# Two graph networks and two expert layers: the preparation of the edge lists in two blocks, and 128-edge halves in the second graph layer

**Profile.** How to read it: one execution, slowest core, us unless ns; L and a number is a source line. 1 busy time by engine, 2 the same in 40 slices (tenths; PEclk the granted TensorE clock), 3 DMA queues, 4 the chain that set the end, 5 groups by cost and what they waited for, 6 DMA issues and landing times. The chain is left out here.

```text
span 3478.1 us, 51218 instructions
## 1 busy us (share of the span) xinstructions
PE 2500.1 (72%) x14080; PEld 1914.7 (55%) x14080; DVE 1343.8 (39%) x4118; ACT 1441.6 (41%) x3690; POOL 2011.4 (58%) x1969
## 2 busy tenths in 40 slices
PE   0156899999999947887036666666666667499997
PEld 0123666678888836776024444444444445488986
DVE  4166889952221142000643444444444435500100
ACT  0025666647650022332354444444444443255553
POOL 0353777777777226663657777777777772033332
PEclk9998999999999958998557667666766768699998
DMA  2574766678888335565367777777777772364232
GB/s 112 191 251 126 209 202 206 206 226 257 269 257 244 123 119 186 181 208 171 104 186 203 202 198 202 202 205 204 206 203 201 205 201 61 124 179 131 37 84 62
DMA packets 314743, 620.94 MB, mean 179 GB/s; under 512 B 82206, under 2 KB 128685, under 8 KB 309777
## 3 DMA queue, kind: packets, MB, share of 16 engines
q1 hardware_dynamic: 207409, 343.11, 30.1%
q0 software_dynamic: 101360, 268.76, 29.2%
q10 hardware_dynamic: 5728, 6.11, 0.5%
HBM read 451.74 MB, written 170.90 MB: 179 GB/s over the span
## 5 line engine op out<-in xcount | busy, mean ns | idle before, releaser
L608 POOL DMA_INDIRECT agg_r_rows<-h_table,parts_and_x x856 | 869.1, 1015 | 296.1 <-issue 218.8
L657 PE MATMUL agg_r_sums<-agg_r_rows,agg_r_onehot 128*128 128x257 f32 x1712 | 703.2, 559 | 389.8 <-DVE agg_r_rows L629 343.6
L657 PEld LDWEIGHTS agg_r_sums<-agg_r_rows,agg_r_onehot 128*128 128x128 f32 x1712 | 430.4, 275 | 645.4 <-issue 581.5
L1412 POOL DMA_INDIRECT rl_buf<-r_table,kinds x608 | 634.4, 1043 | 249.3 <-issue 170.4
L629 DVE TENSOR_TENSOR agg_r_rows<-agg_r_rows,agg_r_rel 128x514 f32<-128x514 f32 x428 | 298.5, 697 | 657.6 <-DMA agg_r_rows<-h_table,parts_and_x 655.6
L575 ACT ACTIVATE agg_r_gap<-iota,parts_and_x 128x128 f32<-128x128 f32 x856 | 295.1, 392 | 496.5 <-PE agg_r_sums L657 470.9
L1782 PE MATMUL f_pH<-f_xT,f_w 128*128 128x128 f32 x2816 | 359.4, 287 | 74.5 <-DMA f_w<-in_L_ffn_w 52.9
L1782 PEld LDWEIGHTS f_pH<-f_xT,f_w 128*128 128x128 f32 x2816 | 343.8, 201 | 106.2 <-DMA f_w<-in_L_ffn_w 57.7
L1134 PE MATMUL ly_acc<-parts,matrix 128*128 128x256 bf16 x1250 | 342.0, 274 | 0.0
L1133 PE MATMUL ly_acc<-parts,matrix 128*128 128x256 bf16 x1250 | 340.2, 272 | 0.0
L1132 PE MATMUL ly_acc<-parts,matrix 128*128 128x257 bf16 (+1 forms) x1250 | 340.0, 272 | 0.0
(11 more groups left out here) (394 smaller groups left out, 3404.2 us busy)
## 6 DMA issues: line engine op xcount, KB each, us to landing
agg_r_rel<-relation_rows SPq DMA_DIRECT2D x428, 260.0 KB, 3.0
relation_rows<-rl_buf SPq DMA_DIRECT2D x304, 260.0 KB, 4.5
f_w<-in_L_ffn_W SPq DMA_DIRECT2D x28, 1024.0 KB, 5.0
f_w<-in_L_ffn_w SPq DMA_DIRECT2D x38, 512.0 KB, 5.8
relation_rows<-f_rr_buf POOLq DMA_DIRECT2D x60, 260.0 KB, 2.8
agg_r_rows<-h_table,parts_and_x POOLq DMA_INDIRECT x856, 3.4
ly_zin<-zh SPq DMA_DIRECT2D x50, 256.0 KB, 4.8
zh<-ly_out SPq DMA_DIRECT2D x50, 256.0 KB, 2.7
```

The costliest lines, as they stand in the source:

```text
L608: pool.indirect_dma_start(rows[:, n % SLOTS, t, :], None, table, bass.IndirectOffsetOnAxis(ap=indices[:, t:t + 1], axis=0)).then_inc(s_row ...
L657: last = nc.tensor.matmul(sums[:, n % BANKS, 0:used], onehot[:, n % BANKS, t, :], rows[:, n % SLOTS, t, 0:used], start=t == 0, stop=t == 1)
L1412: pool.indirect_dma_start(self.buf[:, n, g, :], None, self.table, bass.IndirectOffsetOnAxis(ap=self.c.kinds[:, at:at + 1], axis=0)).then_i ...
```

**Timings so far.**

| what | us |
|---|---|
| median of 3 runs | 3487.85 (3473.99 to 3497.01) |
| profiled execution, and its span | 3479.88, span 3478.1 |
| `edge_blocks` starts (its first load is issued) | 99.01 |
| `gnn0_start` starts (its first VectorE instruction) | 187.76 |
| reload of `a_start`, and first instruction of `matrix_and_layers` | 277.33, 279.27 |
| last instruction of `matrix_and_layers` on VectorE, then the reload's first load | 1218.43, 1221.77 |
| `aggregate`: first gather; last add into `acc` | 1765.92, 2900.51 |
| GpSimd busy, DMA share, granted clock of TensorE, 2200 to 2400 us | 153.66, 0.73, 0.69 |
| the same, 99 to 185 us | 38.77, 0.65, 1.00 |

**Computes.**

```python
x = x + _L0_gnn_ref(_layernorm(x), [src, dst], ...)   # 3 layers: z = (segment_sum(h[src], dst) / deg) @ Wl + b + h @ Wr, then norm, relu, + h
x = x + _L0_ffn_ref(_layernorm(x)[None], ...)[0]      # 16 experts, top 2
# _L1_gnn_ref, for each edge, with r_uv = relation_emb[edge_type]:
m = clifford_linear(h[src] * r_uv, msg_w, msg_b)
gate = sigmoid(r_uv @ gate_w.T + gate_b)
m = m * gate * max(deg_src[src] * deg_dst[dst], 1.0) ** -0.5
h_agg = segment_sum(m, dst)
h_out = clifford_linear(h + h_agg, upd_w, upd_b)
x = x + h_out
x = x + _L1_ffn_ref(_layernorm(x)[None], ...)[0]      # 8 experts, top 2
```

**Modification.**

- The relation table, the small block and `prepare_edges` are one block. Their scratch lies in the room that the matrix takes later (`Arena`). `x` is loaded in it by ScalarE's queue, right after the edges.
- The edges are read back from DRAM only when they had to be put in order. In this input they are in order.
- `group_tables` becomes the tail of `edge_blocks`. `a_start` and the group tables stay on the chip; two blocks that reload tables are gone, and `norm_and_gate` loads the index tables beside its work. `edge_blocks` waits for its lists before it issues other loads.
- `h_table` isn't stored in `gnn0_start` any more.
- 16 of the 40 relation tiles gathered in `edge_blocks` move to `matrix_and_layers`.
- In `aggregate` each half (128 edges) has a node tile, a sum in PSUM and an add of its own. Borders take 24 halves, so 12 more blocks and not 24; 416 blocks for 428. A relation load fills each half from 128 consecutive rows. VectorE adds 2 blocks late, not 3.

```diff
-SLOTS, BANKS, LAG = 12, 6, 3
+SLOTS, BANKS, LAG, HOT = 12, 6, 2, 6
+HALVES, PER_HALF = 2 * BLOCKS, 2 * PER_PART
-SHARES = (40, 40, 608, 120)
+SHARES = (24, 40, 624, 120)
...
 def prepare_edges(...):      # now also the relation table, none_rows, wide_iota, alive
             @block.sync
+                sp.dma_start(gw[:, :], ...); sp.dma_start(gb[:, :], ...)
+                sp.wait_ge(s_clear, 1)
+                sp.dma_start(raw[:, 0:RT - 1, :], ...)
                 sp.dma_start(ed[:, 0:EDGE_TILES, :], ...)
...
-                sp.wait_ge(s_sorted, 1)
-                sp.dma_start(ed[:, 0:EDGE_TILES, :], edges[0:last_row, :]...)
+                sp.wait_ge(s_none, 1)
+                sp.dma_start(relation_rows[last_row:EDGE_ROWS, :]..., none_rows[:, :, :])
...
+            @block.scalar
+                act.wait_ge(s_gates, 1)
+                nc.scalar.activation(gate[:, :], gate[:, :], ACT.Sigmoid)
+                act.wait_ge(s_edges, 48)
+                act.dma_start(c.x[:, :, :]..., I["x"])
...
             @block.vector
-                dve.wait_ge(s_edges, 64)
                 v.tensor_scalar(ints[:, :, 0], ed[:, :, 0], P - 1, None, ALU.bitwise_and)
...
 def edge_blocks(...):
             @block.sync
-                sp.dma_start(start[:, :], c.tab["a_start_d"])
                 sp.dma_start(both[:, :, :, :], c.lists...)
+                sp.wait_ge(s_lists, 16)
                 for out, src in loads:      # no longer x
                     sp.dma_start(out, src, allow_slow_non_contiguous=True).then_inc(s_more, 16)
...
 def aggregate(...):
-    total = BLOCKS + EDGES_AT
+    total = BLOCKS + EDGES_AT // 2
             @block.sync
-                    src = relation_rows[bass.ds(start, BLOCK), :].rearrange("(p k) c -> p (k c)", p=P)
-                    sp.dma_start(rel[:, n % SLOTS, :, :].rearrange("p k c -> p (k c)"), src)
+                    src = relation_rows[n * BLOCK:(n + 1) * BLOCK, :].rearrange("(k p) c -> p k c", p=P)
+                    sp.dma_start(rel[:, n % SLOTS, :, :], src)
...
             @block.vector
+                def add(n):
+                    tiles = [tile_of(2 * (n - LAG) + t) for t in range(2)]
+                    dve.wait_ge(s_sum, n + (SLOTS + 2 - LAG))
+                    for t in range(2):
+                        dve.wait_ge(s_acc, 2 * n + t + BANKS)
+                        here = acc[:, bass.ds(tiles[t], 1), 0:used]
+                        v.tensor_tensor(here, here, sums[:, (2 * (n - LAG) + t) % BANKS, 0:used], ALU.add).then_inc(s_acc, 1)
...
             @block.tensor
                     for t in range(2):
-                        last = nc.tensor.matmul(sums[:, n % BANKS, 0:used], ..., start=t == 0, stop=t == 1)
+                        last = nc.tensor.matmul(sums[:, (2 * n + t) % BANKS, 0:used], ..., start=True, stop=True)
...
-        load_all(nc, "groups", [(c.tab[n][:, :], c.tab[n + "_d"]) for n in (...)] ...)
-            load_all(nc, "a_tables", [(c.tab["a_start"][:, :], c.tab["a_start_d"])])
```

More of the change, by code:

```diff
@@ L138, in dram, with __init__, sb @@
         return self.nc.dram_tensor(name, shape, dt).ap()
+class Arena:
+    def __init__(self, room, size):
+        self.room, self.size, self.at = room, size, 0
+    def sb(self, name, shape, dt=F32):
+        count = int(np.prod(shape[1:]))
+        words = count if dt in (F32, I32) else -(-count // 2)
+        assert self.at + words <= self.size, (name, self.at, words)
+        ap = self.room[0:shape[0], self.at:self.at + words]
+        self.at += words
+        if dt != F32:
+            ap = ap.bitcast(dt)
+        ap = ap[:, 0:count]
+        if len(shape) == 3:
+            ap = ap.rearrange("p (a b) -> p a b", a=shape[1])
+        elif len(shape) == 4:
+            ap = ap.rearrange("p (a b d) -> p a b d", a=shape[1], b=shape[2])
+        return ap
 def bc(ap, shape):
@@ L182, in _, with prepare_edges @@
             nc.vector.tensor_copy(c.ident_b[:, :], c.ident[:, :])
-def prepare_edges(nc, c, given, edges, records):
+def prepare_edges(nc, c, I, edges, records, r_table, relation_rows, room):
     bits = SW.bit_length() - 1
@@ L191, in prepare_edges @@
     last_row = EDGE_TILES * P
+    given = I["edges"]
+    last_rel = RELATIONS - (RT - 1) * P
     with Core(nc) as k:
[L194 to L199, removed]
+        m = Arena(room, NT * MW // 4 + NT * GW // 2)
+        none_rows = k.sb("none_rows", [P, 8, W1])
+        wide_i = k.sb("wide_i", [P, WIDE], I32)
+        rel, raw, prod = k.sb("rel", [P, RT, W1]), k.sb("rel_raw", [P, RT, D]), k.sb("rel_prod", [P, RT, D])
+        gw, gb, gate = k.sb("rel_gw", [P, D]), k.sb("rel_gb", [P, 1]), k.sb("rel_gate", [P, RT])
+        ed = m.sb("ed", [P, EDGE_TILES + 1, 4], I32)
+        ints = m.sb("ed_ints", [P, EDGE_TILES + 1, 4], I32)
+        rec = m.sb("rec", [P, EDGE_TILES, 4])
+        low = m.sb("low", [P, EDGE_TILES])
+        lists = m.sb("lists", [P, 2, EDGE_TILES])
+        key = m.sb("key", [P, EDGE_TILES + 1], BF16)
@@ L208, in prepare_edges @@
[L208 to L213, removed]
+        hit = m.sb("hit", [P, HITS, EDGE_TILES], BF16)
+        falls, base, near = m.sb("falls", [P, 1]), m.sb("falls_base", [P, 1]), m.sb("falls_near", [P, 1])
+        strip_at, span_hit = m.sb("strip_at", [P, STRIPS]), m.sb("span_hit", [P, SPANS, STRIPS])
@@ L214, in prepare_edges @@
+        span_count, upto = m.sb("span_count", [P, SPANS]), m.sb("strip_upto", [1, 2, STRIPS])
+        counts = m.sb("counts", [P, NT * P // SW])
+        none = m.sb("none", [P, 8, 4])
+        hit_f, run, zeros, pos = (m.sb(x, [P, EDGE_TILES]) for x in ("hit_f", "run", "zeros", "pos"))
+        pos_i = m.sb("pos_i", [P, EDGE_TILES], I32)
+        first = m.sb("first", [P, STRIPS])
+        strip_ends = m.sb("strip_ends", [P, STRIPS])
         SCAT = 8
-        slot_pos = k.sb("slot_pos", [P, SCAT], I32)
@@ L328, in _ @@
                 v.tensor_tensor(rec[:, :, 1], rec[:, :, 1], low[:, :], ALU.add).then_inc(s_rec, 1)
+                dve.wait_ge(s_sigmoid, 1)
+                v.tensor_tensor(rel[:, :, 0:D], raw[:, :, :], bc(gate[:, :].unsqueeze(2), [P, RT, D]), ALU.mult)
+                v.tensor_copy(rel[:, :, D], gate[:, :]).then_inc(s_rel, 1)
             @block.gpsimd
             def _(pool):
+                pool.iota(wide_i[:, :], pattern=[[1, WIDE]], base=0, channel_multiplier=0).then_inc(s_wide, 1)
+                pool.memset(c.alive[:, :], 1.0).then_inc(s_alive, 1)
+                pool.wait_ge(s_alive, 1)
+                pool.affine_select(out=c.alive[:, :], in_=c.alive[:, :], compare_op=ALU.is_gt, fill=0.0,
+                                   base=TAIL, pattern=[[0, 1]], channel_multiplier=-1)
                 pool.iota(pos_i[:, :], pattern=[[1, EDGE_TILES]], base=0, channel_multiplier=EDGE_TILES).then_inc(s_iota, 1)
@@ L349, in _ @@
                         pool.sem_inc(s_gate, 1)
+                    pool.dma_start(ed[:, 0:EDGE_TILES, :], edges[0:last_row, :].rearrange(by_edge, p=P)).then_inc(s_again, 16)
+                    pool.wait_ge(s_again, 16)
                 with pool.Else():
@@ L384, in edge_blocks @@
         extra = k.ps("eb_extra", [P, 512])
-        s_start, s_lists, s_link, s_row, s_near, s_turn, s_spread, s_out, s_saved, s_more, s_pick = (k.sem(f"eb_{x}") for x in (
-            "start", "lists", "link", "row", "near", "turn", "spread", "out", "saved", "more", "pick"))
+        s_tot, s_c, s_cum, s_u, s_groups, s_tables = (k.sem(f"gt_{x}") for x in ("tot", "c", "cum", "u", "groups", "tables"))
+        s_lists, s_link, s_row, s_near, s_turn, s_spread, s_out, s_saved, s_more, s_pick = (k.sem(f"eb_{x}") for x in (
+            "lists", "link", "row", "near", "turn", "spread", "out", "saved", "more", "pick"))
         work = RelationRows(nc, c, k, "re", *relation)
@@ L400, in _ @@
             def _(sp):
-                sp.dma_start(start[:, :], c.tab["a_start_d"]).then_inc(s_start, 16)
-                sp.dma_start(both[:, :, :, :], c.lists.rearrange("a (n b e) -> n a b e", n=PARTS, b=PER_PART)).then_inc(s_lists, 16)
+                sp.dma_start(both[:, :, :, :], c.lists.rearrange("a (n b e) -> n a b e", n=PARTS, b=PER_HALF)).then_inc(s_lists, 16)
+                sp.wait_ge(s_lists, 16)
                 for out, src in loads:
@@ L445, in _ @@
                     out = src_out if q < 2 else near_out
-                    view = out[:, 0:BLOCKS, q % 2].rearrange("p (n b) -> p b n", b=PER_PART)
+                    view = out[:, 0:HALVES].rearrange("p (n b) -> p b n", b=PER_HALF)[:, (q % 2) * PER_PART:(q % 2 + 1) * PER_PART, :]
                     v.tensor_copy(view, turned[:, q, 0:BLOCKS].rearrange("p (b n) -> p b n", b=PER_PART))
                 dve.wait_ge(s_turn, 2)
-                for q in range(2):
-                    v.tensor_copy(src_out[:, BLOCKS:, q], extra[:, q * 32:q * 32 + EDGES_AT])
-                    last = v.tensor_tensor(near_out[:, BLOCKS:, q], shift[:, :], extra[:, 64 + q * 32:64 + q * 32 + EDGES_AT], ALU.subtract)
@@ L452, in _ @@
```

(144 more changed lines are left out.)

244 lines of the change are left out of this document (86 added, 158 removed).

**After the run.** Run time went down by 2.7%.

The kernel takes 3387.23 us (median of 4 runs, 3382.95 to 3391.06) against 3480.92 us for the kernel before on the same chip: a ratio of 0.9728, 95% interval 0.9699 to 0.9757. The profiled execution took 3386.84 us, its span is 3384.6 us, 93.5 us shorter than the 3478.1 us of before.

| stage, by first and last instruction | before, us | after, us | difference |
|---|---|---|---|
| start to the first load of `edge_blocks` | 99.0 | 60.0 | -39.0 |
| `edge_blocks`, to the first norm | 88.7 | 74.7 | -14.0 |
| first norm (and reload of `a_start`), to the matrix | 91.5 | 88.9 | -2.6 |
| matrix and its three layers | 939.3 | 938.8 | -0.5 |
| gap to `norm_and_gate` (with the reload of tables) | 15.4 | 6.3 | -9.1 |

What follows compares the result with a forecast made beforehand. Barriers and DMA round trips bound the front, GpSimd's gathers the second graph layer. Savings of 75 (front) + 12 (reloads) + 2 (store) + 31 (second graph layer) = 120 us gave 3368 us, range 3340 to 3408.

Steps and rivals of the forecast that it cites:

- The first block: Merged front block: ends near 62 us instead of 99; edges some 18 us earlier, the 10.88 us reread wait gone.
- The second block: `edge_blocks`: lists waited 52.81 us behind x; without x, lists first and 24 gathers, 50 us instead of 88.7.
- Group tables at the tail: Group tables and their save, about 12 us, leave the first block; about 8 us returns at the second's tail.
- Reloads and the missing store: Two dropped reloads save about 12 us, 8 from the 15.38 us gap; the missing store of h perhaps 2.
- The second graph layer: GpSimd's 856 gathers set 2.65 us a block; twelve blocks fewer save about 32 us, entered in the sum as 31.
- The price of the second add: Second graph layer: VectorE pays 416 ns a block more, 173 us in all, fitting into its 657.6 us wait.
- The fear of the other side: Second graph layer: period rises from 2.65 to 3.0 us, stage 1248 instead of 1134 us, total about 3513 us.

**Why the forecast of 3368 us held in its range, and which step of it failed.**

The range of 3340 to 3408 us and the direction held: 3387.2 us, 94 us less than before. The forecast gain was 120 us, so 26 us are missing. The time is off by 19 us only: the forecast started from 3487.9 us, the median of three runs of the kernel before, which a fourth run brought to 3480.9, and these 7 us are luck. Nearly all that is missing (24.7 us) comes from one wrong cause in the front, with small terms either way.

**The main cause of the gain.** In the profiled executions 53 of 93.5 us come from the front (39.0 from the first block, 14.0 from the second), 28.4 from the second graph layer, and 9.1 from the dropped reload of tables. With the second graph layer alone put back as it was the kernel took 3414.3 us instead of 3387.2, so 27 us are the layer's and some 66 are the rest's. How the front's 53 us divide among the parts of the change is read from the timelines; no run took back the merged first block alone.

**The first block.** It was to end near 62 us instead of 99, with the edges 18 us earlier and no wait for their reread. It ended at 60.0; the edges came 19.4 us earlier, and the split of the records followed at 36.74 us where it had been at 66.70. In three parts: 19.4 us from the edges' earlier arrival, 10.5 from there to the split (the wait for the reread had been 10.88), 9.1 from the split to the end. This step was right.

**The second block: the step that failed.** The forecast said that the lists came only at 154.21 us because they stood behind the load of x, whose issue alone held the queue for 30.18 us, and that with x gone the block would take 50 us instead of 88.7. It took 74.7. Of the forecast's 38.7 us, 24.7 did not come. The cause was the lists' own load. It brings 808 KB to 101 partitions, and in the kernel after, with x elsewhere and the lists alone in front, it still took 50.3 us, which is 827,392 bytes / 50.3 us = 16 GB/s. Its 202 packets ran one after another, never more than two at a time. Cut into a load of 96 partitions and one of 5, up to 19 ran at a time, it took 6.6 us, the block 45.2 us, and the kernel 3356.2 us instead of 3387.2. So the 50 us would have held for the rest of the block. The same cut in the kernel before, with x still right behind, brought the lists in 7 us and the issue of x down from 30.18 to 0.36 us. With x put back behind the uncut lists, the lists came 4.1 us later and the kernel after took 5 us more, with intervals that overlap. So the blame was the wrong way round: the lists' load held x's issue, x did not hold the lists. The row said which transfer VectorE waited for; it did not say why that transfer was slow, and the order of issue (lists at 99.28 us, x at 99.58) spoke against the reading given.

The step had a second fault. It started from the late arrival of the lists, but in the kernel before the lists did not set the end of the block. The block ended at 187.8 us. VectorE, which works on the lists, had been idle for 20.87 us by then; the last of the block's 40 gathers started at 179.4 us, and the gathers had waited 31.2 us in all for their stores to free a buffer. With the lists' load cut in the kernel before they waited 15.4 us, and the block ended 16.7 us earlier. So in the kernel before the narrow load cost time through the gathers' waits, and with 24 gathers in place of 40 through the lists themselves. How much of those waits is the load itself and how much is x, whose packets began only at 131.0 us with the load uncut and at 102.9 us with it cut, was not parted.

The Trainium skill, page "DMA: Bandwidth & Descriptors", section "Why a DMA increments its semaphore by 16 and not by 1", states that a copy is spread over the largest number of engines, at most 16, that divides the slowest dimension of both sides, so that 127 partitions use one engine and 96 use 16. By that rule 101, a prime number, gives one engine, and 96 and 5 give 16 and 5. The traces don't name the engine of a packet, but they agree: one packet of 4 bytes follows the data of the uncut load, and 21 come with the two loads of the cut.

**Group tables at the tail.** About 8 us were to come back at the end of the second block. They did, from 122.7 to 130.5 us on VectorE. They don't depend on the lists, and VectorE sat idle for 49.47 us before those came; that order was not tried otherwise.

**Reloads and the missing store.** Forecast 12 and 2 us; measured 9.1 us at `norm_and_gate` and 2.6 us from the first norm to the matrix, reload and store together: 11.7 against 14.

**The second graph layer.** The forecast was 31 us in the sum, from 12 blocks fewer at 2.65 us (which is 31.8), with GpSimd's gathers as the limit; 28.4 us were measured. The mechanism was right. With the layer put back, the period was 2.64 us a block, with one add a block, against 2.66 with two, so VectorE does not set it. GpSimd is busy for 153.5 us of 200 in either form, and its 153 gathers there have 0.30 us between them at the least, which fills the 200 us; no run took gathers away alone. The price of the second add was short of what came: 173 us were reckoned for VectorE (416 ns a block). The adds themselves took that, 353.5 us instead of 179.1, but the idle time just before them rose from 9.9 to 353.0 us too, 248.1 us of it with no releaser but issue. That is 518 us more at the adds, 1.24 us a block. The two lookups of a tile number ahead of the adds are the instructions that stand there; that they are the cause was not tested apart, and the one lookup of the form before stood ahead of the multiplication, so not all of the 518 us need be new. It cost nothing only because VectorE had waited 655.6 us for gathered rows (the forecast's 657.6 is all the idle time ahead of the multiplications); now it waits 99.4.

**The fear of the other side** (shorter pieces, a second add, only two blocks late, 3.0 us a block) did not come: 2.66 us a block, and a DMA share of 0.73 as before.

**What to carry to other kernels.**

When a row shows a wait for a transfer, divide its bytes by its time before blaming its neighbours: 16 GB/s on a core that moves over 200 GB/s in other stretches is a reason to suspect the transfer itself. Look at the number of partitions: 96 and 5 took 6.6 us where 101 took 50.3. Ask of a late transfer also whether it ends the stage: in the kernel before the gathers did. And where an instruction gets a lookup of its own, leave room for more than its own time: here two adds of 0.42 us a block came with 0.85 us of idle time before them, hidden only because GpSimd was slower still.

**What the runs showed of the hardware that was not expected.**

- One load of 808 KB to 101 partitions moved 16 GB/s, one packet of 4096 bytes after another, while one of 1024 KB to 128 partitions landed in 5.2 us; 96 and 5 partitions together took 6.6 us from issue to use. Other traffic beside it made little difference (49.5, 52.8 and 53.7 us of waiting).
- A load issued behind it on the same queue took 30.1 to 30.2 us to issue in both kernels where it stood there, and 0.36 us where the lists were cut. Stores of relation rows, from another queue, landed in 6.8 us (median) beside the uncut load and in 3.3 us beside the cut one.
- The gathers kept their pace through all of this, 0.95 us for most and 0.30 us between, but for the stalls in which they waited for a store to free its buffer: 31.2 us over 40 gathers in the kernel before, 15.4 us with its lists cut.
